# A keyed cumulative attention and a mixture-of-experts block in fp32: another source for the warm-up matmuls, weights on another queue, and a new order on all engines

## The chip, the cores and the metric

The kernel runs on one core of a Trainium2 chip. The metric is the device time of one execution in microseconds, the median of three runs. Each core has TensorE (PE, matrix products), VectorE (DVE), ScalarE (ACT), GpSimd (POOL) and SyncE (SP, which here only issues transfers). Engines run their own instruction lists in order and wait for each other through semaphores.

## The reference

Eight blocks (b) of 256 tokens (l) with 128 features (d); all in fp32.

```python
V = X @ Wv
K = exp(X @ Wk)
S = cumsum(K * V, axis=1) / (cumsum(K, axis=1) + 1e-6)
O = S * sigmoid(X @ Wq)
x1 = layernorm(X + O @ Wc)
# experts, chosen once per block from the mean over its tokens
rw = softmax(x1.mean(axis=1) @ Wr + br)          # 8 experts
w, i = top_k(rw, 2); w = softmax(w)
out = sum over the two: w_k * (gelu(x1 @ W1[i_k] + b1[i_k]) @ W2[i_k] + b2[i_k])
y = layernorm(out + x1) * gamma + beta
result = layernorm(x1 + y)
```

W1 is 128x512 for each expert, W2 512x128.

## The kernel before

Features lie on the 128 partitions for the attention, tokens for the norms. PE projects X to keys, values and queries (`project_first` for blocks 0 and 1 alone, `project_k`, `project_v`, `project_q` for pairs of blocks), ACT takes exp, copy and tanh of them out of PSUM, DVE makes the two running sums (`sum_keys`, `sum_kv`), the reciprocal (`invert_keys`), and the gated product (`gate_kv`, `attend`); POOL multiplies keys and values (`k_times_v`). `attn_out` multiplies by `wc_half`, DVE adds X (`add_x`) and takes mean and variance (`pair_stats`, `add_eps`, `negate_mean`), POOL raises the variance to -0.5 (`power`) and scales the mean (`shift_mean`), and ACT applies both (`norm1`). PE transposes x1 (`transpose_x1`), ACT copies it out with its sum (`evacuate_x1t`), PE makes the router's logits (`router`), DVE finds the two experts (`add_br`, `sort_logits`, `find_experts`), and SP reads their numbers and fetches w1, w2 and b2 of both (`fetch`). PE computes each expert's first product in two halves (`up(b, k, half)`: block, which of the two experts, half), ACT applies Gelu, PE the second product (`down`), DVE combines the two (`combine_first`, `combine_second`), and a second and third norm follow (`norm2`, `scale_gamma`, `add_x1`, `norm3`). The last block goes in two halves of 128 tokens with a square root on ACT in place of the power (`root_last`, `down_last` and the other functions with `last`).

Every block passes through buffers that are used again four blocks later, and PSUM through eight banks, so a piece of work waits for its inputs and for the reader of what it overwrites. An fp32 matmul shows as two records on PE.

The order of the work on every engine is written out as a list of calls at the end of each engine's function: PE from L398, ACT from L586, DVE from L911, POOL from L1208. An engine never skips a call that has to wait, so the place of a call in its list decides who is held up. `keep_warm(n, to)` issues n matmuls on constants; the first `WARM` stand ahead of all work, the `bridge` ones fill waits. SP issues the input loads first, in the order of L216 to L226, then the fetches, then the stores. ACT issues the three loads of the attention's weights: key weights (L495), value and query weights (L496), output weights (L497).

## Time and profile before

| | |
|---|---|
| median of three runs | 90.7 us (90.2 to 91.0) |
| profiled execution | 90.38 us |
| its span, first to last instruction | 88.6 us |
| PE, DVE, ACT, POOL busy | 80.7, 71.2, 60.7, 43.2 us |
| mean granted clock of TensorE | 0.987 |
| moved by DMA | 13.22 MB |

The profile is of one execution. Its times count from the span's start. Busy time is that in which an engine executes; PE's records overlap, so their ends are less telling than the distance between starts. The page shows each engine's busy share, the chain of work that ended last and the costliest groups of instructions; the timeline lists instructions in order of time and merges equal neighbours (x14 is a row of 14); the DMA view gives the time from an issue to its landing.

### The profile page before, as it was taken

Reading aid. Unit: us, or ns where it says so; the run is one execution under the profiler, and the core shown is the slowest. Engines: PE = TensorE matmul, PEld = TensorE weight load, DVE = VectorE, ACT = ScalarE, POOL = GpSimd, SP = SyncE. Lnnn points to the kernel's source line nnn. Section 1 sums busy time; section 2 is a strip of 40 time slices with the busy share of each in tenths; the row PEclk is TensorE's granted clock in tenths of the full one; section 3 lists DMA queues with packets and bytes.
Section 4 is the critical chain, followed back from the end, with each engine's and each line's share of the span. In section 5 each row is a group of like instructions: output and inputs, shape, how many; then the busy total and the mean of one; then the engine's idle time right before and its main releaser. Section 6 shows DMA issues by size and latency. Waiting matters only on the chain.

```text
span 88.6 us, 1988 instructions
## 1 busy us (share of the span) xinstructions
PE 80.7 (91%) x508; PEld 70.4 (79%) x508; DVE 71.2 (80%) x264; ACT 60.7 (68%) x162; POOL 43.2 (49%) x77
## 2 busy tenths in 40 slices
PE   4989999989999999999999999999999999998500
PEld 4966446468799899989989998899999989988400
DVE  1049999999999999999999968959366587398890
ACT  0524737977863697089793785986895978999730
POOL 0006061169135326661835707376868776966500
PEclk9999999999999999999999999999999999999995
DMA  1898920048608917747814987804988732120222
GB/s 28 206 370 178 317 58 0 0 116 233 185 17 198 293 42 141 255 146 209 286 43 127 246 230 246 219 15 119 258 236 251 233 101 59 56 66 0 59 63 59
DMA packets 12780, 13.22 MB, mean 149 GB/s; under 512 B 1248, under 2 KB 8288, under 8 KB 12768
## 3 DMA queue, kind: packets, MB, share of 16 engines
q1 hardware_dynamic: 12336, 12.82, 51.7%
q10 hardware_dynamic: 432, 0.26, 1.0%
q8 instruction: 4, 0.07, 0.3%
q14 instruction: 8, 0.07, 0.2%
HBM read 12.03 MB, written 1.05 MB: 148 GB/s over the span
## 4 chain that ended last, share of the span: by engine, by line
PE 61%; DVE 15%; POOL 7%; issue 6%; DMA 4%; ACT 3%; POOLq 1%; ACTq 0%; DVEq 0%
PE bank L364 27%; PE bank L379 23%; DMA wkvqc<-in_wkvqc 4%; PE bank L333 4%; PE bank L288 3%; POOL rstd L1175 2%; PE bank L344 2%; PE bank L296 2%; DVE k_inv L698 2%; DVE stats L733 2%; POOL x_b L1187 2%; DVE k_sum L693 2%; POOL shift L1181 1%; ACT x L526 1%; ACT fin L526 1%
## 5 line engine op out<-in xcount | busy, mean ns | idle before, releaser
L364 PE MATMUL bank<-x_t,w1b 128*128 128x256 f32 x128 | 31.3, 384 | 0.1
L546 ACT ACTIVATE h_t<-bank,w1b 128x256 f32<-128x256 f32 x64 | 25.9, 467 | 5.9 <-PE bank L379 3.7
L379 PEld LDWEIGHTS bank<-w,h_t 128*128 128x128 f32 x224 | 26.7, 192 | 0.5
L379 PE MATMUL bank<-w,h_t 128*128 128x128 f32 x224 | 26.9, 275 | 0.0
L364 PEld LDWEIGHTS bank<-x_t,w1b 128*128 128x128 f32 x128 | 22.8, 190 | 2.8 <-DMA w1b<-in_w1b 0.3
L1175 POOL TENSOR_TENSOR rstd<-var_eps,neg_half 128x2 f32<-128x2 f32 x22 | 17.2, 782 | 15.5 <-DVE var_eps L744 15.2
L698 DVE RECIPROCAL k_inv<-k_sum 128x256 f32<-128x256 f32 x8 | 13.9, 1744 | 0.0
L1167 POOL TENSOR_TENSOR kv<-k_exp,v_sb 128x256 f32<-128x256 f32 x8 | 6.2, 788 | 9.9 <-ACT v_sb L514 9.9
L693 DVE TENSOR_TENSOR_SCAN k_sum<-ones,k_exp 128x256 f32<-128x256 f32 x8 | 5.5, 682 | 4.3 <-ACT k_exp L509 4.3
L526 ACT ACTIVATE x<-res,shift,rstd 128x128 f32<-128x128 f32 x16 | 7.0, 485 | 2.6 <-POOL shift L1181 2.6
L1181 POOL TENSOR_TENSOR shift<-neg_mean,rstd 128x2 f32<-128x2 f32 x21 | 4.3, 209 | 8.7 <-DVE neg_mean L749 7.1
L1187 POOL TENSOR_TENSOR x_b<-x,b2c 128x256 f32<-128x256 f32 x8 | 6.0, 758 | 4.9 <-DVE b2c L814 4.9
L296 PE MATMUL bank<-xt,wkvqc 128*128 128x512 f32 x18 | 8.3, 597 | 0.0
L526 ACT ACTIVATE fin<-u,shift,rstd 128x128 f32<-128x128 f32 x14 | 6.1, 486 | 1.1 <-POOL shift L1181 1.1
L311 PEld LDWEIGHTS bank<-ones 128*128 128x128 f32 x30 | 5.2, 256 | 2.2 <-DVE neg_half L913 1.2
L311 PE MATMUL bank<-ones 128*128 128x128 f32 x30 | 5.4, 347 | 1.2 <-DVE neg_half L913 1.2
L830 DVE SCALAR_TENSOR_TENSOR y<-bank,w_top,y 128x256 f32<-128x256 f32 x7 | 3.3, 469 | 3.7 <-issue 2.4
L526 ACT ACTIVATE z<-y,shift,rstd 128x128 f32<-128x128 f32 x12 | 5.3, 486 | 1.2 <-POOL shift L1181 1.1
L1197 POOL TENSOR_TENSOR x_beta<-x,rows 128x256 f32<-128x256 f32 x8 | 5.9, 753 | 0.0
L702 DVE TENSOR_TENSOR_SCAN kv_sum<-ones,kv 128x256 f32<-128x256 f32 x8 | 5.8, 726 | 0.0
L296 PEld LDWEIGHTS bank<-xt,wkvqc 128*128 128x128 f32 x18 | 3.3, 190 | 2.9 <-issue 2.9
L333 PE MATMUL bank<-wc_half,o_t 128*128 128x128 f32 x32 | 5.3, 288 | 0.0
(65 smaller groups left out, 113.1 us busy)
## 6 DMA issues: line engine op xcount, KB each, us to landing
w1b<-in_w1b SPq DMA_DIRECT2D x16, 258.0 KB, 3.0
w<-in_w SPq DMA_DIRECT2D x16, 256.0 KB, 3.7
b<-in_b SPq DMA_DIRECT2D x16, 64.0 KB, 3.5
x_tok<-in_x SPq DMA_DIRECT2D x1, 896.0 KB, 7.5
out<-fin SPq DMA_DIRECT2D x7, 128.0 KB, 1.8
xt<-in_xt SPq DMA_DIRECT2D x3, 256.0 KB, 4.5
xt<-in_xt SPq DMA_DIRECT2D x2, 128.0 KB, 3.2
rows<-in_rows SPq DMA_DIRECT2D x1, 132.0 KB, 5.1
```

Of the source, the lines that this page charges most:

```text
L296: pe.matmul(kvq_ps[g % 2][n][:, :], wkvqc[:, n * D:(n + 1) * D], xt[:, g * GS:(g + 1) * GS], start=True, stop=True).then_inc(ready, 1)
L311: pe.matmul(to, ones[:, 0:128], ones[:, 0:D], start=True, stop=True)
L333: mm = pe.matmul(attn_ps[:, t * D:(t + 1) * D], o_t[b % R][:, t * 128:(t + 1) * 128], wc_half[:, :], start=True, stop=True)
L364: mm = pe.matmul(h_ps[k][half][:, (c % 2) * S:(c % 2 + 1) * S], w1b[s][:, c * D:(c + 1) * D], x1_t[b % R][:, :], start=True, stop=True)
L379: mm = pe.matmul(out_ps[k][:, t * D:(t + 1) * D], h_t[k][:, c, t * 128:(t + 1) * 128], w2[s][:, c, :], start=(c == 0), stop=(c == NF - 1))
L526: a = nc.scalar.activation(dst[:, t, :], src[:, t, :], ACT.Identity, bias=shift[n][b % R][:, t:t + 1], scale=rstd[n][b % R][:, t:t + 1])
L546: a = nc.scalar.activation(h_t[k][:, c, :], h_ps[k][half][:, (c % 2) * S:(c % 2 + 1) * S], ACT.Gelu, bias=w1b[TOP_K * (b % R) + k][:, F + ...
L693: nc.vector.tensor_tensor_scan(k_sum[b % R][:, :], ones[:, :], cols(k_exp, b), ATTN_EPS, ALU.mult, ALU.add).then_inc(k_sum_ok, 1)
L698: nc.vector.reciprocal(k_inv[b % R][:, :], k_sum[b % R][:, :]).then_inc(k_inv_ok, 1)
L1167: nc.gpsimd.tensor_tensor(kv[b % R][:, :], k_exp[:, b * S:(b + 1) * S], v_sb[:, b * S:(b + 1) * S], ALU.mult).then_inc(kv_ok, 1)
L1175: nc.gpsimd.tensor_tensor(rstd[n][b % R][:, :], var_eps[n][b % R][:, :], neg_half[:, :], ALU.pow).then_inc(rstd_ok[n], 1)
L1187: nc.gpsimd.tensor_tensor(x1_b2[b % R][:, :, :], x1[b % R][:, :, :], b2c[b % 2][:, :].unsqueeze(1).to_broadcast([128, NT, D]), ALU.add).th ...
```

## The change

The matmuls that only keep PE busy read a constant one of the framework, broadcast from one column, in place of the tile `ones`, so PE's wait for `ones` goes. There are six instead of seven ahead of the work, and seven instead of eight in the bridges. The value and query weights are loaded from SP's queue, second in it, instead of ACT's. The lists of calls of PE, ACT, DVE and POOL are new; each still has the same calls, apart from the bridges.

```diff
--- before.py
+++ after.py
@@ -30,7 +30,7 @@
-    WARM = 7
+    WARM = 6
...
+        one = nc.const_aps.tensor(1.0, (128, 1), F32)
...
@@ -214,6 +215,7 @@
             sp.dma_start(xt[:, 0:S], xt_d[:, 0:S]).then_inc(in_xt[0], 16)
+            sp.dma_start(wkvqc[:, D:3 * D], wkvqc_d[:, D:3 * D]).then_inc(in_vq, 16)
             sp.dma_start(xt[:, S:2 * S], xt_d[:, S:2 * S]).then_inc(in_xt[1], 16)
...
@@ -308,7 +310,7 @@
             def keep_warm(n, to):
 
                 for _ in range(n):
-                    pe.matmul(to, ones[:, 0:128], ones[:, 0:D], start=True, stop=True)
+                    pe.matmul(to, one.to_broadcast([128, 128]), one.to_broadcast([128, D]), start=True, stop=True)
...
@@ -395,89 +397,88 @@
-            pe.wait_ge(const_ok, 1)
             keep_warm(WARM, warm_ps)
             project_first(0, 0, k_in_ps)
             project_first(0, 1, v_in_ps)
+            project_first(1, 0, k_in_ps)
+            project_first(1, 1, v_in_ps)
             project_first(0, 2, q_in_ps)
-            project_first(1, 1, v_in_ps)
-            project_first(1, 0, k_in_ps)
+            project_k(1)
+            project_v(1)
+            project_k(2)
+            attn_out(0)
             project_first(1, 2, q_in_ps)
-            project_v(1)
-            project_k(1)
+            project_v(2)
+            project_v(3)
             project_q(1)
-            attn_out(0)
-            project_k(2)
+            bridge_attention(1, 2)
+            transpose_x1(0)
+            attn_out(1)
+            router(0)
             project_q(2)
             project_q(3)
             project_k(3)
-            bridge_norm(0, 2)
-            transpose_x1(0)
-            attn_out(1)
-            router(0)
-            project_v(2)
-            project_v(3)
-            bridge_norm(1, 6)
+            bridge_attention(2, 5)
             transpose_x1(1)
             attn_out(2)
             up(0, 0, 0)
             router(1)
+            up(0, 1, 0)
             up(0, 0, 1)
-            up(0, 1, 0)
             up(0, 1, 1)
+            attn_out(3)
             down(0, 0)
-            attn_out(3)
             down(0, 1)
             transpose_x1(2)
             up(1, 0, 0)
             router(2)
+            up(1, 1, 0)
+            transpose_x1(3)
             up(1, 0, 1)
-            up(1, 1, 0)
+            router(3)
             attn_out(4)
             up(1, 1, 1)
             down(1, 0)
-            transpose_x1(3)
-            down(1, 1)
-            router(3)
-            attn_out(5)
             up(2, 0, 0)
             up(2, 0, 1)
+            transpose_x1(4)
+            down(1, 1)
+            router(4)
+            attn_out(5)
             up(2, 1, 0)
             up(2, 1, 1)
+            up(3, 0, 0)
+            up(3, 0, 1)
+            up(3, 1, 0)
+            attn_out(6)
             down(2, 0)
-            transpose_x1(4)
-            up(3, 0, 0)
-            router(4)
-            up(3, 0, 1)
             transpose_x1(5)
-            up(3, 1, 0)
+            up(3, 1, 1)
             router(5)
-            attn_out(6)
-            up(3, 1, 1)
             down(2, 1)
+            up(4, 0, 0)
+            up(4, 0, 1)
             down(3, 0)
+            transpose_x1(6)
+            up(4, 1, 0)
+            router(6)
             attn_out(7)
...
@@ -493,7 +494,6 @@
             act.dma_start(wkvqc[:, 0:D], wkvqc_d[:, 0:D]).then_inc(in_k, 16)
-            act.dma_start(wkvqc[:, D:3 * D], wkvqc_d[:, D:3 * D]).then_inc(in_vq, 16)
             act.dma_start(wkvqc[:, 3 * D:4 * D], wkvqc_d[:, 3 * D:4 * D]).then_inc(in_c, 16)
...
@@ -584,101 +584,101 @@
...
             gelu(3, 1, 0)
+            router_tanh8(5)
             norm1(6)
+            router_tanh2(3)
+            router_tanh2(4)
             gelu(3, 1, 1)
             evacuate_x1t(6)
...
             gelu(7, 1, 1)
             load_sqrt()
+            root_last(1, 0)
             norm3(5)
-            root_last(1, 0)
+            root_last(1, 1)
             norm3(6)
-            root_last(1, 1)
             root_last(2, 0)
             root_last(2, 1)
...
@@ -922,226 +922,226 @@
             sum_kv(1)
             add_x(0)
             pair_stats(0, res1[0], 0, res1_ok, 1)
-            gate_kv(1)
             add_eps(0, 0)
             negate_mean(0, 0)
+            gate_kv(1)
+            invert_keys(1)
             halve_br()
-            invert_keys(1)
             attend(1)
+            sum_kv(2)
             sum_keys(2)
-            sum_kv(2)
+            add_br(0)
             add_x(1)
-            add_br(0)
             sort_logits(0)
             find_experts(0)
             pair_stats(0, res1[1], 1, res1_ok, 2)
+            gate_kv(2)
             add_eps(0, 1)
-            gate_kv(2)
             negate_mean(0, 1)
             invert_keys(2)
             attend(2)
...
             combine_first_last(0)
-            pair_stats(2, u[0], 6, u_ok, 7)
-            add_eps(2, 6)
-            negate_mean(2, 5)
             combine_second_last(0)
             pair_stats_last(1, 0, y[(B - 1) % 2], y_last_ok[0])
+            negate_mean(2, 5)
             combine_first_last(1)
+            add_eps(2, 6)
+            center_last(0)
             negate_mean(2, 6)
-            center_last(0)
             invert_root_last(1, 0)
             combine_second_last(1)
...
```

Three places in which the lists differ, as the built programs have them. First PE, from the bridge ahead of block 1's transposition to block 0's first products (`w1b0` and `w1b1` are the two experts' weights, `bank0`, `bank1` take the first's halves, `bank5`, `bank6` the second's). Before:

```order
L311 MATMUL bank4<-ones 128x128 x6
L344 MATMUL bank4<-ident,x1_1 128x128 x2
L333 MATMUL bank3<-wc_half,o_t2 128x128 x2
L364 MATMUL bank0<-x1_t0,w1b0 128x256 x2
L350 MATMUL bank4<-wr,x1_sum1 128x8
L364 MATMUL bank1<-x1_t0,w1b0 128x256 x2
L364 MATMUL bank5<-x1_t0,w1b1 128x256 x2
L364 MATMUL bank6<-x1_t0,w1b1 128x256 x2
```

Now:

```order
L313 MATMUL bank3<-const-float32-1.0 128x128 x5
L346 MATMUL bank4<-ident,x1_1 128x128 x2
L335 MATMUL bank3<-wc_half,o_t2 128x128 x2
L366 MATMUL bank0<-x1_t0,w1b0 128x256 x2
L352 MATMUL bank4<-wr,x1_sum1 128x8
L366 MATMUL bank5<-x1_t0,w1b1 128x256 x2
L366 MATMUL bank1<-x1_t0,w1b0 128x256 x2
L366 MATMUL bank6<-x1_t0,w1b1 128x256 x2
```

The second expert's first half has moved ahead of the first expert's second half, and the projections ahead of the bridge are others.

ACT, from block 0's norm to the first Gelu (`h_t`; ACT_TABLE_LOAD fetches the tables of a function). Before:

```order
L526 ACTIVATE x1_0<-res1_0,shift0_0,rstd0_0 128x128 x2
L538 ACTIVATE x1_t0,x1_sum0<-bank4 128x256
L509 ACTIVATE k_exp<-bank5 128x512
L581 ACT_TABLE_LOAD
L581 ACTIVATE gelu_warm<-ones 128x1
L520 ACTIVATE q_tanh<-bank7 128x512
L526 ACTIVATE x1_1<-res1_1,shift0_1,rstd0_1 128x128 x2
L514 COPY v_sb<-bank1 128x512
L514 COPY v_sb<-bank6 128x512
L553 ACTIVATE th8_0<-top0 128x8
L538 ACTIVATE x1_t1,x1_sum1<-bank4 128x256
L546 ACTIVATE h_t0<-bank0,w1b0 128x256 x2
```

Now:

```order
L538 ACTIVATE x1_t0,x1_sum0<-bank4 128x256
L520 ACTIVATE q_tanh<-bank7 128x512
L514 COPY v_sb<-bank1 128x512
L520 ACTIVATE q_tanh<-bank2 128x512
L520 ACTIVATE q_tanh<-bank7 128x512
L526 ACTIVATE x1_1<-res1_1,shift0_1,rstd0_1 128x128 x2
L514 COPY v_sb<-bank6 128x512
L509 ACTIVATE k_exp<-bank5 128x512
L538 ACTIVATE x1_t1,x1_sum1<-bank4 128x256
L581 ACT_TABLE_LOAD
L581 ACTIVATE gelu_warm<-ones 128x1
L546 ACTIVATE h_t0<-bank0,w1b0 128x256 x2
```

The table load has moved from ahead of block 1's norm to right before the first Gelu.

ACT, the end of the list (`fin1` is block 5's result, `fin0` block 6's). Before:

```order
L546 ACTIVATE h_t1<-bank5,w1b7 128x256 x2
L546 ACTIVATE h_t1<-bank6,w1b7 128x256 x2
L584 ACT_TABLE_LOAD
L584 ACTIVATE sqrt_warm<-ones 128x1
L526 ACTIVATE fin1<-u_1,shift2_1,rstd2_1 128x128 x2
L566 ACTIVATE last_std1_0<-last_stats1_0,eps_col 128x1
L526 ACTIVATE fin0<-u_0,shift2_2,rstd2_2 128x128 x2
L566 ACTIVATE last_std1_1<-last_stats1_1,eps_col 128x1
L566 ACTIVATE last_std2_0<-last_stats2_0,eps_col 128x1
L566 ACTIVATE last_std2_1<-last_stats2_1,eps_col 128x1
```

Now:

```order
L546 ACTIVATE h_t1<-bank5,w1b7 128x256 x2
L546 ACTIVATE h_t1<-bank6,w1b7 128x256 x2
L584 ACT_TABLE_LOAD
L584 ACTIVATE sqrt_warm<-ones 128x1
L566 ACTIVATE last_std1_0<-last_stats1_0,eps_col 128x1
L526 ACTIVATE fin1<-u_1,shift2_1,rstd2_1 128x128 x2
L566 ACTIVATE last_std1_1<-last_stats1_1,eps_col 128x1
L526 ACTIVATE fin0<-u_0,shift2_2,rstd2_2 128x128 x2
L566 ACTIVATE last_std2_0<-last_stats2_0,eps_col 128x1
L566 ACTIVATE last_std2_1<-last_stats2_1,eps_col 128x1
```

Each root of the last block's second norm has moved ahead of one of the two norms that write a result.

## Rows read from the trace of the kernel before

**Rows 1.** Page, sections 1 and 2: engines, then busy tenths in 40 slices of 2.2 us.
```profile
PE 80.7 (91%) x508; PEld 70.4 (79%) x508; DVE 71.2 (80%) x264; ACT 60.7 (68%) x162; POOL 43.2 (49%) x77
...
PE   4989999989999999999999999999999999998500
...
DVE  1049999999999999999999968959366587398890
```

**Rows 2.** Timeline of PE (start, duration, engine, line, operation, count, idle before).
```profile
1.20 3.31 PE L311 MATMUL bank<-ones 128*128 128x128 f32 x14 [1.20 <-DVE neg_half L913]
...
4.34 0.60 PE L288 MATMUL bank<-xt,wkvqc 128*128 128x256 f32 x2
...
19.61 0.44 PE L344 MATMUL bank<-ident,x 128*128 128x128 f32 x2 [0.40 <-ACT x L526]
...
21.62 2.99 PE L364 MATMUL bank<-x_t,w1b 128*128 128x256 f32 x12
...
28.47 0.38 PE L344 MATMUL bank<-ident,x 128*128 128x128 f32 x2
...
57.00 0.38 PE L344 MATMUL bank<-ident,x 128*128 128x128 f32 x2
57.44 1.10 PE L364 MATMUL bank<-x_t,w1b 128*128 128x256 f32 x4
```

**Rows 3.** Chain that ended last: start us, us, what.
```profile
20.78 0.86 PE bank L364 x4
...
24.61 1.78 PE bank L379 x16
```

**Rows 4.** First loads, windows of the DMA view: KB each, us to landing.
```profile
wkvqc<-in_wkvqc ACTq DMA_DIRECT2D x1, 64.0 KB, 2.9
...
xt<-in_xt SPq DMA_DIRECT2D x1, 128.0 KB, 3.7
...
wkvqc<-in_wkvqc ACTq DMA_DIRECT2D x1, 128.0 KB, 3.9
...
wkvqc<-in_wkvqc ACTq DMA_DIRECT2D x1, 64.0 KB, 4.6
```

**Rows 5.** Timeline of DVE.
```profile
6.26 0.23 DVE L721 TENSOR_SCALAR wc_half<-wkvqc 128x128 f32<-128x128 f32 x1
...
8.06 1.08 DVE L702 TENSOR_TENSOR_SCAN kv_sum<-ones,kv 128x256 f32<-128x256 f32 x1
...
16.64 0.09 DVE L766 MATCH_VALUE_LOAD top_i<-top,logits 128x8 f32 x1
...
85.75 0.35 DVE L908 TENSOR_SCALAR fin<-u,last_stats,last_rstd 128x128 f32<-128x128 f32 x1
```

**Rows 6.** Timeline of the issues on SP.
```profile
17.86 1.46 SPq L239 DMA_DIRECT2D w1b<-in_w1b  x2
...
82.53 0.37 SPq L250 DMA_DIRECT2D out<-fin  x1
```

**Rows 7.** DMA view, windows of 0.7 us or less: second fetches of `w1b`, us to landing.
```profile
w1b<-in_w1b SPq DMA_DIRECT2D x1, 258.0 KB, 3.6
...
w1b<-in_w1b SPq DMA_DIRECT2D x1, 258.0 KB, 3.2
...
w1b<-in_w1b SPq DMA_DIRECT2D x1, 258.0 KB, 4.2
```

**Rows 8.** Timeline of ACT.
```profile
81.63 0.88 ACT L526 ACTIVATE fin<-u,shift,rstd 128x128 f32<-128x128 f32 x2 [0.18 <-POOL shift L1181]
```

**Rows 9.** DMA view, window 82 to 83 us: the store of block 5.
```profile
out<-fin SPq DMA_DIRECT2D x1, 128.0 KB, 2.7
```

**Rows 10.** Page, sections 5 and 6: count, busy us, mean ns; KB, us to landing.
```profile
L1175 POOL TENSOR_TENSOR rstd<-var_eps,neg_half 128x2 f32<-128x2 f32 x22 | 17.2, 782 | 15.5 <-DVE var_eps L744 15.2
...
L702 DVE TENSOR_TENSOR_SCAN kv_sum<-ones,kv 128x256 f32<-128x256 f32 x8 | 5.8, 726 | 0.0
...
out<-fin SPq DMA_DIRECT2D x7, 128.0 KB, 1.8
```

More of the change, by code:

```diff
@@ L586, in _ @@
             exp_k(0)
-            tanh_q(0)
             copy_v(0)
@@ L605, in _ @@
+            evacuate_x1t(1)
+            load_gelu()
+            gelu(0, 0, 0)
             router_tanh8(0)
-            evacuate_x1t(1)
-            gelu(0, 0, 0)
             gelu(0, 0, 1)
+            router_tanh8(1)
             gelu(0, 1, 0)
             gelu(0, 1, 1)
-            router_tanh8(1)
+            norm1(2)
             router_tanh2(0)
-            norm1(2)
             evacuate_x1t(2)
+            norm1(3)
             gelu(1, 0, 0)
+            router_tanh8(2)
+            evacuate_x1t(3)
@@ L616, in _ @@
+            gelu(1, 1, 0)
             gelu(1, 0, 1)
-            router_tanh8(2)
             router_tanh2(1)
-            gelu(1, 1, 0)
-            norm1(3)
             gelu(1, 1, 1)
-            evacuate_x1t(3)
+            norm1(4)
+            evacuate_x1t(4)
+            gelu(2, 0, 0)
+            gelu(2, 0, 1)
             router_tanh8(3)
-            gelu(2, 0, 0)
+            gelu(2, 1, 0)
+            gelu(2, 1, 1)
+            norm2(0)
             router_tanh2(2)
-            gelu(2, 0, 1)
@@ L954, in _ @@
-            find_experts(1)
+            add_eps(0, 2)
             exp_sum_inverse(0)
-            add_eps(0, 2)
-            attend(3)
-            exp_gap(0)
+            negate_mean(0, 2)
+            add_x(3)
+            pair_stats(0, res1[3], 3, res1_ok, 4)
+            negate_mean(0, 3)
+            exp_denominator(1)
+            add_eps(0, 3)
             sum_kv(4)
-            sum_keys(4)
-            exp_denominator(1)
+            invert_keys(4)
+            gate_kv(4)
             top_weights(0)
-            negate_mean(0, 2)
@@ L964, in _ @@
             exp_inverse(1)
+            add_br(2)
+            exp_sum(1)
             weigh_b2(0)
-            gate_kv(4)
-            add_x(3)
+            sort_logits(2)
+            find_experts(2)
             sum_b2(0)
-            exp_sum(1)
-            invert_keys(4)
-            pair_stats(0, res1[3], 3, res1_ok, 4)
-            add_br(2)
             attend(4)
-            sort_logits(2)
-            exp_gap(1)
-            add_eps(0, 3)
-            exp_sum_inverse(1)
-            combine_first(0)
@@ L996, in _ @@
+            gate_kv(6)
+            add_x(5)
+            invert_keys(6)
+            pair_stats(0, res1[1], 5, res1_ok, 6)
+            add_br(4)
+            exp_denominator(3)
+            negate_mean(1, 0)
+            negate_mean(0, 5)
+            add_eps(0, 5)
+            attend(6)
+            sort_logits(4)
             combine_first(1)
-            add_br(3)
-            pair_stats(0, res1[0], 4, res1_ok, 5)
-            sort_logits(3)
             exp_gap(2)
-            add_eps(0, 4)
@@ L1002, in _ @@
-            find_experts(3)
-            add_eps(1, 0)
-            sum_keys(6)
-            add_x(5)
-            negate_mean(0, 4)
-            sum_kv(6)
+            find_experts(4)
             combine_second(1)
+            add_x1(0)
+            add_x(6)
+            pair_stats(1, y[1], 1, y_ok, 2)
+            sum_kv(7)
             top_weights(2)
+            pair_stats(2, u[0], 0, u_ok, 1)
+            exp_inverse(3)
             weigh_b2(2)
-            pair_stats(1, y[1], 1, y_ok, 2)
@@ L1035, in _ @@
+            exp_gap(3)
+            exp_gap(4)
+            negate_mean(0, 6)
+            combine_second(2)
+            exp_sum_inverse(4)
+            sort_logits(5)
+            pair_stats(1, y[0], 2, y_ok, 3)
+            invert_keys(7)
+            find_experts(5)
+            negate_mean(1, 1)
+            top_weights(3)
+            negate_mean(1, 2)
             gate_kv(7)
-            sort_logits(5)
+            top_weights(4)
+            add_eps(1, 2)
+            weigh_b2(3)
             attend(7)
-            exp_inverse(3)
```

339 lines of the change are left out of this document (156 added, 183 removed).

## The prediction

> **What bounds the kernel now.** I read the page's table of engines first: TensorE (PE) is busy 91% of the span, and nothing else comes near it except VectorE (DVE). The page's 40 slices say where: PE's digit is 9 in every slice from the tenth to the 36th, 20 to 80 us, so no other engine can give more there than PE's own small gaps. DVE shows 9 up to the 23rd slice, 51 us, so it is a close second for the first half [rows 1]. The timeline of PE shows that every group follows the last until the end: the waits it names after 20 us are tenths [rows 2]. The chain gives the unit prices: half an expert's first product (`up`) 0.86 us, a second product (`down`) 1.78 us [rows 3]. So the time has three parts. Before about 20 us PE waits for block 0 and 1 to pass through DVE, POOL and ACT: the last thing it waits for is block 1's norm on ACT, ahead of the transposition at 19.61 [rows 2]. From there to 83.1 us PE is the bound. Then 5.5 us of small instructions of DVE and the last store close the span.
>
> **What each part of the change does.** Times "before" are those of the trace, "now" are mine.
>
> *Warm-up.* PE starts on `ones` at 1.20, when DVE has written it. The constant one is written by POOL ahead of the block, so PE's start falls between 0.75 (the first issue of another engine) and 1.20; I take 0.85. The 14 records of 7 warm matmuls take 3.14 us, 0.224 each, twice the 0.111 of the same shape in the chain's `down`, so PE ran at 1.2 GHz, and it rose to 2.4 about when the first projection began [rows 2, 3]. Six matmuls take 2.7 us and end at 3.55. The key weights land at 0.74 + 2.9 = 3.64 [rows 4] on a queue that is not touched, so the first projection moves from 4.34 to 3.8. Its product leaves 0.2 us earlier if PE is still at 1.2 GHz then, 0.5 if not. I take 0.2.
>
> By the Trainium skill ("TensorE: Matmul & The Clock Gate", Part 1) the moment of the rise is not tied to the kernel's start and differs from run to run, so an earlier first matmul need not bring an earlier rise. By the row alone, 3.14 us after the first matmul, the rise would come at 4.0 and this term would be nearer 0.5.
>
> *Queues.* Value and query weights take the second place on SP's queue. The second transfer there, of the same 128 KB, takes 3.7 us from its issue at 1.20, to 4.9; on ACT's queue the weights took 3.9, from 1.17 to 5.1 [rows 4]. So value comes 0.2 us earlier, which nobody needs: the scan that reads it is queued behind the reciprocal of the keys. Everything behind it on SP is issued 0.46 us later. The second block's columns then land near 5.4, which is when PE asks for them; the rest has more slack. The output weights move up on ACT's queue. They landed at 1.67 + 4.6 = 6.27 and DVE's halving of them started at 6.26, right behind the landing and 0.1 after the key scan ended [rows 4, 5]; now they land by 5.1 and that 0.1 goes.
>
> *The front's order.* The first value scan took 1.08 us [rows 5] where the mean of the eight is 0.73 [rows 10]. POOL multiplies block 1's keys and values at that time; now this product waits for a later projection and may overlap less. I take 0.2, between 0 and 0.35. With 0.2 and 0.1 from above DVE has block 0's attention 0.5 us earlier. `add_eps(0)` now goes ahead of `gate_kv(1)`, 0.3 us more for block 0's norm. On PE `router(0)` stands behind `attn_out(1)`, which waits for DVE; I get 15.0 for it against 15.7, `find_experts(0)` at 16.0 against 16.64 [rows 5], and the first expert fetch at 17.2 against 17.86 [rows 6]. For block 1 `gate_kv(2)` (0.35) is now ahead of `add_eps(1)`, so its transposition gains only 0.3: 19.3 against 19.61. One warm matmul less in the bridges lies inside that wait and costs nothing; without the wait it would be 0.22 us.
>
> *Where this gain goes.* `up(0, 1, 0)` is now ahead of `up(0, 0, 1)`. It needs the second expert's weights, which were issued 1.12 us after the first's (two issues in 1.46 us, the second of 0.34) [rows 6] and took 3.6 us (3.2 and 4.2 are in the trace too) [rows 7]. Now: 17.2 + 1.12 + 3.6 = 21.9. PE would be there at 21.2, waits 0.7, and three `up` pieces stand behind it where two did. Before, they landed at 17.86 + 1.12 + 3.6 = 22.6, and PE waited for them too: its twelve records at 21.62 took 0.25 more than 12 x 0.216 [rows 2]. From its weights to the transposition of block 2 there were 1.73 + 0.45 + 3.57 = 5.8 us, now 2.59 + 0.45 + 3.57 = 6.6 (0.45 is `attn_out(3)`). That gives 21.95 + 6.6 = 28.6 against 28.47 [rows 2]; with 3.2 us it is 28.2, with 4.2 it is 29.2. I take +0.1.
>
> ScalarE (ACT) loads the table for Gelu no longer in the idle stretch ahead of block 1's norm but right before the first Gelu, at 20.7 to 22.0 by my walk. The first Gelus end near 24.6, PE needs them at 25.0: hidden, with 0.4 us of cover; without it, up to 0.8 us.
>
> *The middle.* The products are the same. What a better order can take back is PE's small gaps from 28.5 to 78.8, most of it at 57.00, where two records of 0.11 are followed by the next at 57.44 [rows 2], 0.22 lost, and some hundredths after each router: 0.35 at most. Against it, transpositions come much earlier: that of block 4 now stands behind block 2's first two `up` pieces instead of behind its first `down`. Behind block 2's transposition come 6 `up`, a `down`, an attention product, two routers and two transpositions, 8.1 us, so PE is there at 36.7. `attn_out(4)` ends at 32.4, DVE gets to `add_x(4)` at 32.9, and with 0.4 for it, 0.4 for the stats, 0.7 for a key scan and 0.4 for small ones the power is released at 34.8; it takes 0.8 in the mean [rows 10], and up to 1.2 beside a busy DVE; with the shift and the two halves of the norm x1 is there at 37.1, a wait of 0.4. A second such place is `up(4, 1, 0)`: it waits for `gelu(3, 1, 1)`, which on ACT stands behind `router_tanh8(5)`, `norm1(6)` and two small router calls; I get 0.4 there, within the error of a walk that long. Taking 0.35 off and putting half of the 0.8 on leaves 0; the bounds are -0.35 and +0.8.
>
> *The tail.* `norm3(5)` moves behind `root_last(1, 0)`, and its mean behind the last block's stats: it starts at 82.6 instead of 81.63 [rows 8]. Its store was issued at 82.53 [rows 6] and landed 2.7 us later [rows 9], at 85.2, half a microsecond before `finish_last(0)` at 85.75 [rows 5], which waits for it. Now it is issued at 83.55: with the median of 1.8 us [rows 10] it lands at 85.35, in time; with 2.7 at 86.25, and the end slips by 0.5. I take 0, bounds 0 and +0.5.
>
> *Sum.* The profiled execution took 90.38 us around a span of 88.6. Front +0.1, middle 0, tail 0: 90.5. The median of the runs shown is 90.7 (90.2 to 91.0), 0.3 above the profiled one; I leave that 0.3 to the range. A measurement of this kernel tells about 1%, 0.9 us, from no change, so this is **no change**.
>
> **Rivals.**
> *The front's gain is kept.* The fetch goes earlier by 0.8 instead of 0.65, the pair of weights takes 3.2, and the clock has risen when the keys are projected (0.3 more): 16.8 + 1.12 + 3.2 + 6.65 puts block 2's transposition at 27.8, 0.7 ahead, and the middle gives its 0.35: 90.38 - 1.05 = 89.3. For it: DVE has 0.3 us less to wait for in many places when all starts earlier, and my walk's coincidences may be slack in truth. Against: the second expert's weights cannot land earlier than the router lets them.
> *Block 4 and 6 come too late.* DVE is the queue on which all x1 hang, and it has no idle slice from 9 to 51 us [rows 1]; its 256-column reciprocals sit between the instructions that PE waits for. The point from which it decides is x1 of block 4 after 36.7. If DVE is 0.5 us later there than I have it, PE waits 0.9 at block 4 and some 0.5 at `up(4, 1, 0)`: 90.5 + 1.4 = 91.9, slower. Against it: the front starts 0.5 us earlier and DVE with it.
> *The clock rises late.* PE now pauses between the keys (done near 4.7) and the values (4.9 to 5.0), and before the keys. If the rise missed the first five projections, ten records at twice 0.216 us add 2.1 us to PE, of which about 1.5 reaches block 0's attention: 90.5 + 1.5 = 92.0. Before, the rise came near 4.34 over an unbroken stretch [rows 2]; the pauses are tenths, so I give it little.
> *Warm-up does not start earlier.* PE's first instruction may need as long as it did. Then six matmuls end at 3.9 and the first term loses 0.1: no other result.
>
> **Chances.** Forecast with its bounds 0.51, gain kept 0.29, late blocks 0.14, late clock 0.06. Faster by over 1% 0.29, within 1% 0.51, slower 0.20. The predicted time is the forecast's, 90.5; its own range is 89.8 (-0.3 for the weights, -0.35 for the middle) to 91.5 (two of the three upper bounds of 0.7, 0.8 and 0.5 hardly fall together). The range for all of them takes in most of the gain and the nearer slow cases: 89.2 to 91.6.
>
> **What will show it.** The first matmul record at 0.85 and a first projection at 3.8; the router's first fetch near 17.2; PE waiting on `w1b` for 0.5 us or more near 21.5; block 2 transposed at 28.2 to 29.2; a wait of PE for ACT's x1 near 36.7; Gelu of block 3 and PE near 53; the store of block 5 landing before or after the last but one DVE instruction. I am wrong if PE passes 21.5 without a wait, or if its gaps after 30 us sum to more than 1 us.

## Result: 93.24 us, 2.6% slower, and the profile after

The changed kernel takes 93.24 us (median of 10 runs, 92.69 to 95.37) against 90.9 (90.2 to 91.59) for the kernel before on the same chip: a ratio of 1.026, 95% interval 1.022 to 1.030. All ratios here leave out runs in a slower state, over 1.5% above the fastest of the same kernel, as the one of 95.37 is. Its profiled execution took 93.0 us around a span of 91.2; before it was 90.38 and 88.6. So 2.6 us were added to the profiled execution, where I had forecast +0.1 and a range up to 91.6. The forecast of no change was wrong.

The page of the changed kernel, engines, then busy tenths in 40 slices (2.28 us each here), then three of the costliest groups:

```profile
PE 81.2 (89%) x504; PEld 70.1 (77%) x504; DVE 72.6 (80%) x264; ACT 60.7 (67%) x162; POOL 43.6 (48%) x77
...
PE   6899799986999899999999999999999959998500
...
DVE  1069999999999999999979999938593092389991
...
L526 ACT ACTIVATE fin<-u,shift,rstd 128x128 f32<-128x128 f32 x14 | 6.1, 485 | 2.5 <-DMA out<-fin 1.9
...
L858 DVE TENSOR_TENSOR u<-zg,x_beta 128x256 f32<-128x256 f32 x6 | 2.5, 423 | 4.6 <-ACT fin L526 3.6
```

PE's busy time is the same within 0.5 us, so PE waits more. Where its digits were 9 from the tenth slice to the 36th [rows 1], there is now a 6 in the tenth (20.5 to 22.8 us), an 8 in the 14th (29.6 to 31.9) and a 5 in the 33rd (73.0 to 75.2). DVE, with no digit under 3 from the third slice to the 39th before [rows 1], reads 0 in the 32nd (70.7 to 73.0). The last two rows name it: ACT's third norm (the one that writes a result) waited 1.9 us for a store of results, and DVE 3.6 us for that norm.

The timeline of PE (start, duration, engine, line, operation, output and inputs, count, idle time before and what ended it):

```profile
0.79 2.90 PE L313 MATMUL bank<-const-float32-1.0 128*128 128x128 f32 x12 [0.79 <-PEq L1306]
4.00 2.55 PE L290 MATMUL bank<-xt,wkvqc 128*128 128x256 f32 x10 [0.31 <-DMA wkvqc<-in_wkvqc]
...
19.34 0.44 PE L346 MATMUL bank<-ident,x 128*128 128x128 f32 x2
...
21.49 0.28 PE L352 MATMUL bank<-wr,x_sum 128*128 128x8 f32 x2
22.47 2.86 PE L366 MATMUL bank<-x_t,w1b 128*128 128x256 f32 x12 [0.69 <-DMA w1b<-in_w1b]
...
29.18 0.38 PE L346 MATMUL bank<-ident,x 128*128 128x128 f32 x2
...
30.82 1.13 PE L366 MATMUL bank<-x_t,w1b 128*128 128x256 f32 x4 [0.28 <-DMA w1b<-in_w1b]
...
53.79 0.38 PE L346 MATMUL bank<-ident,x 128*128 128x128 f32 x2
54.31 1.10 PE L366 MATMUL bank<-x_t,w1b 128*128 128x256 f32 x4
...
71.42 1.95 PE L381 MATMUL bank<-w,h_t 128*128 128x128 f32 x16
74.41 1.96 PE L366 MATMUL bank<-x_t,w1b 128*128 128x256 f32 x8 [1.04 <-ACT h_t L546]
...
82.80 2.92 PE L396 MATMUL bank<-w,h_t 128*128 128x128 f32 x24 [0.24 <-ACT h_t L546]
```

I take as a gap the time from one group's start to the next, less 0.216 us for each record of 256 columns, 0.111 for each of 128 and 0.07 for each of the router's. Against the kernel before, PE loses 0.71 us until block 2 is transposed (29.18 against 28.47 [rows 2]), then 1.9 us until its last group, which starts at 82.80 where it had started at 80.19. Of these 1.9, 1.2 is the gap ahead of 74.41 (16 records cost 1.78, and 2.99 passed) and 0.4 the one between the router's product at 30.26 and 30.82. The gap ahead of 54.31 is 0.3, but before there was one of 0.2 ahead of 57.44 [rows 2], so it adds 0.1; the other 0.2 is spread over gaps of about a tenth. The first of DVE's two last `fin` starts at 88.37 instead of 85.75 [rows 5], again 2.6 later. Everything was lost ahead of PE's last group, nothing behind it.

**The largest piece.** ACT's timeline, then that of the issues on SP, then the chain of waits (start, us, what), all of the changed kernel:

```profile
71.75 0.88 ACT L526 ACTIVATE fin<-u,shift,rstd 128x128 f32<-128x128 f32 x2 [1.94 <-DMA out<-fin]
...
72.72 1.54 ACT L546 ACTIVATE h_t<-bank,w1b 128x256 f32<-128x256 f32 x4
```
```profile
64.35 1.43 SPq L241 DMA_DIRECT2D w1b<-in_w1b  x2
...
68.28 4.75 SPq L252 DMA_DIRECT2D out<-fin  x3
```
```profile
68.28 3.45 DMA out<-fin
72.15 0.48 ACT fin L526
...
73.44 0.83 ACT h_t L546 x2
74.41 1.96 PE bank L366 x8
```

The instruction at 71.75 is `norm3(2)`. It writes `fin[0]`, the same buffer as block 0's result, and so waits for `store(0)`. Block 0's result was written from 58.1 to 58.9 us (the first two of L526's records with `fin`), but on SP its store stands behind `fetch(7)`, whose first issue waits for the eighth router until 64.35. The store is issued at 68.28, runs beside that fetch's last transfers and takes 3.45 us to land, where 1.8 is the median. Behind `norm3(2)` on ACT stand the Gelus of block 6, and behind these PE.

In the kernel before the store was just as late. Its issues on SP, the DMA view at 68.3 to 68.6 us, and ACT, all of the kernel before:

```profile
68.47 0.95 SPq L250 DMA_DIRECT2D out<-fin  x2
```
```profile
out<-fin SPq DMA_DIRECT2D x1, 128.0 KB, 3.4
```
```profile
72.59 0.88 ACT L526 ACTIVATE fin<-u,shift,rstd 128x128 f32<-128x128 f32 x2 [0.49 <-POOL shift L1181]
```

The store landed at 68.47 + 3.4 = 71.87. But there `norm3(2)` stood behind three Gelus of block 6, waited last for its mean from POOL, and started at 72.59: the wait for the store existed with 0.7 us of slack, and no row names it. The new order puts `norm3(2)` ahead of `gelu(6, 0, 0)`, where it is ready at about 69.8.

**The front.** DVE's timeline of the changed kernel, then POOL's:

```profile
5.95 0.69 DVE L721 TENSOR_SCALAR wc_half<-wkvqc 128x128 f32<-128x128 f32 x1
...
16.30 0.09 DVE L766 MATCH_VALUE_LOAD top_i<-top,logits 128x8 f32 x1
...
17.25 1.75 DVE L698 RECIPROCAL k_inv<-k_sum 128x256 f32<-128x256 f32 x1
19.09 0.93 DVE L716 TENSOR_TENSOR o_t<-kv_gate,k_inv 128x256 f32<-128x256 f32 x1
19.94 1.21 DVE L693 TENSOR_TENSOR_SCAN k_sum<-ones,k_exp 128x256 f32<-128x256 f32 x1
21.07 1.14 DVE L702 TENSOR_TENSOR_SCAN kv_sum<-ones,kv 128x256 f32<-128x256 f32 x1
...
24.98 0.09 DVE L766 MATCH_VALUE_LOAD top_i<-top,logits 128x8 f32 x1
```
```profile
18.33 1.41 POOL L1167 TENSOR_TENSOR kv<-k_exp,v_sb 128x256 f32<-128x256 f32 x2
19.70 1.97 POOL L1197 TENSOR_TENSOR x_beta<-x,rows 128x256 f32<-128x256 f32 x2
```

From 19.1 to 22.2 us three DVE instructions take 0.93, 1.21 and 1.14 us. Undisturbed they take 0.42, 0.68 and 0.68, and at 15 us of this same trace the two scans do. Each one runs beside POOL's products and additions of 256 columns, and starts after one of these; the new order has moved the two additions (`add_beta(0)` and `(1)`, with `x_beta` as output) from about 35 us to this place. The reciprocal at 17.25, which reads one tile and has POOL's product beside it from 18.33, keeps its 1.75 us. The Trainium skill ("SBUF — State Buffer", section "Who interferes with whom") has it that a DVE instruction with two SBUF inputs contends with a GpSimd instruction that reads SBUF, while one with a single input, outside the modes that use both ports, does not. The trace agrees in both halves: 0.51, 0.53 and 0.46 us more for the three, nothing for the reciprocal.

### The profile page after: what moved, and what is told of

Same layout as the page of the kernel before. It is cut to its first block, busy times and chain, and to the rows that moved or that the text cites. A ratio compares the mean times of both kernels' runs of the same rounds, so it can differ in the third digit from the quotient of the medians.

```text
span 91.2 us, 1980 instructions
## 1 busy us (share of the span) xinstructions
PE 81.2 (89%) x504; PEld 70.1 (77%) x504; DVE 72.6 (80%) x264; ACT 60.7 (67%) x162; POOL 43.6 (48%) x77
## 4 chain that ended last, share of the span: by engine, by line
DVE 31%; PE 30%; DMA 11%; issue 10%; ACT 6%; SPq 5%; POOL 3%; DVEq 0%; ACTq 0%; POOLq 0%
PE bank L366 14%; PE bank L381 12%; DVE k_inv L698 6%; DMA w1b<-in_w1b 4%; DMA out<-fin 4%; DMA wkvqc<-in_wkvqc 3%; DVE k_sum L693 3%; DVE kv_sum L702 3%; ACT h_t L546 2%; SPq L240 2%; DVE stats L733 2%; PE bank L335 2%; DVE res L727 2%; DVE o_t L716 2%; ACT fin L526 2%
## 5 line engine op out<-in xcount | busy, mean ns | idle before, releaser
L1175 POOL TENSOR_TENSOR rstd<-var_eps,neg_half 128x2 f32<-128x2 f32 x22 | 16.6, 754 | 25.1 <-DVE var_eps L744 24.8
L526 ACT ACTIVATE x<-res,shift,rstd 128x128 f32<-128x128 f32 x16 | 7.0, 485 | 4.6 <-POOL shift L1181 4.6
L1187 POOL TENSOR_TENSOR x_b<-x,b2c 128x256 f32<-128x256 f32 x8 | 6.7, 834 | 6.4 <-DVE b2c L814 6.4
L1167 POOL TENSOR_TENSOR kv<-k_exp,v_sb 128x256 f32<-128x256 f32 x8 | 5.7, 726 | 5.7 <-ACT v_sb L514 5.4
L526 ACT ACTIVATE fin<-u,shift,rstd 128x128 f32<-128x128 f32 x14 | 6.1, 485 | 2.5 <-DMA out<-fin 1.9
L526 ACT ACTIVATE z<-y,shift,rstd 128x128 f32<-128x128 f32 x12 | 5.3, 490 | 2.5 <-POOL shift L1181 2.5
L1197 POOL TENSOR_TENSOR x_beta<-x,rows 128x256 f32<-128x256 f32 x8 | 6.6, 844 | 0.0
L858 DVE TENSOR_TENSOR u<-zg,x_beta 128x256 f32<-128x256 f32 x6 | 2.5, 423 | 4.6 <-ACT fin L526 3.6
L335 PEld LDWEIGHTS bank<-wc_half,o_t 128*128 128x128 f32 x32 | 4.3, 191 | 2.2 <-DVE o_t L716 2.0
L313 PEld LDWEIGHTS bank<-const-float32-1.0 128*128 128x128 f32 x26 | 4.5, 255 | 1.7 <-issue 1.7
```

What stands on the lines that cost most here:

```text
L335: mm = pe.matmul(attn_ps[:, t * D:(t + 1) * D], o_t[b % R][:, t * 128:(t + 1) * 128], wc_half[:, :], start=True, stop=True)
L526: a = nc.scalar.activation(dst[:, t, :], src[:, t, :], ACT.Identity, bias=shift[n][b % R][:, t:t + 1], scale=rstd[n][b % R][:, t:t + 1])
L1175: nc.gpsimd.tensor_tensor(rstd[n][b % R][:, :], var_eps[n][b % R][:, :], neg_half[:, :], ALU.pow).then_inc(rstd_ok[n], 1)
L1187: nc.gpsimd.tensor_tensor(x1_b2[b % R][:, :, :], x1[b % R][:, :, :], b2c[b % 2][:, :].unsqueeze(1).to_broadcast([128, NT, D]), ALU.add).th ...
L1197: nc.gpsimd.tensor_tensor(x1_beta[b % R][:, :, :], x1[b % R][:, :, :], beta_row.unsqueeze(1).to_broadcast([128, NT, D]), ALU.add).then_inc ...
```

## Experiments

Two theories stood at the start, one for each place. **S**: the store's buffer costs 1.2 us. **C**: POOL beside DVE, with the up-weights of block 0 and 1, costs most of the rest in the front. The rival to both is that the new order is slower in many small places. Each ratio is that of the kernel's runs to those of the kernel before on the same chip. The runs were made on three chips, so kernels are best compared by their ratios.

### Four result buffers

```
-        fin = [sb(f"fin{p}", [128, NT, D]) for p in range(2)]
+        fin = [sb(f"fin{p}", [128, NT, D]) for p in range(R)]
...
-                if b >= 2:
-                    act.wait_ge(out_dma[b % 2], 16 * (b // 2))
+                if b >= R:
+                    act.wait_ge(out_dma[b % R], 16 * (b // R))
```

(R is 4; the stores, their semaphores and the last block's wait likewise.)

> The changed kernel with four result buffers (fin) instead of two; nothing else. Theory S (a store behind the fetches): in the changed kernel norm3(2) stood on ACT for 1.94 us until the store of block 0 had landed at 71.7 us, and that store can only be issued when SP is through the last fetch at 67.9; the Gelu of block 6 and PE (1.04 us idle, 1.2 us between the groups at 71.42 and 74.41) wait behind it. With four buffers norm3(2) waits for no store: 1.0 to 1.2 us faster than the changed kernel, so about 92.0 to 92.2, ratio to the kernel before about 1.013. Rival D (DVE is late as a whole, the store only the last of several): another wait takes its place and 0 to 0.4 us is gained, ratio 1.021 or more.

Measured: 91.96 us, ratio 1.0147 (1.0105 to 1.0190), 1.3 us less than the changed kernel took and 1.1% by the ratios. ACT's timeline, then PE's, of this kernel:

```profile
69.62 0.86 ACT L527 ACTIVATE fin<-u,shift,rstd 128x128 f32<-128x128 f32 x2
```
```profile
71.33 1.95 PE L382 MATMUL bank<-w,h_t 128*128 128x128 f32 x16
73.11 1.89 PE L367 MATMUL bank<-x_t,w1b 128*128 128x256 f32 x8
```

`norm3(2)` starts at 69.62, and PE goes from one group to the next in 1.78 us. S holds, at its full price. The wait ahead of 30.82, of which S says nothing, is gone in this trace too; the run with the additions moved takes that up.

### The store one step earlier

```
-            fetch(7)
             store(0)
+            fetch(7)
```

> The changed kernel with one step moved on SP: the store of block 0 stands ahead of the last fetch instead of behind it; still two result buffers. In the changed kernel's trace block 0's result is written at 58.1 us, its store is issued at 68.28 and landed near 71.7, and the third norm of block 2 waits 1.94 us for it, with PE 1.2 us idle behind. Theory S (the wait is made by the store's place in SP's order, not by the number of buffers or the DMA itself): the store is issued by 63 us, nothing waits for it, and the time falls as with four buffers, to 91.8 to 92.2 us, PE's wait before 74 us gone. Rival (the last fetch, now behind a store, or the store's own traffic costs as much as it frees, or four buffers helped in another way): 92.8 to 93.4 us.

Measured: 92.25 us, ratio 1.0142 (1.0085 to 1.0198), on the ratio the same as four buffers. SP's issues, then ACT:

```profile
64.47 0.43 SPq L252 DMA_DIRECT2D out<-fin  x1
65.80 1.46 SPq L241 DMA_DIRECT2D w1b<-in_w1b  x2
```
```profile
69.76 0.86 ACT L526 ACTIVATE fin<-u,shift,rstd 128x128 f32<-128x128 f32 x2
```

The store is issued at 64.47, 1.5 us later than I expected, because SP was still held in the fetch before; it landed 2.9 us later, ahead of the norm by 2.4 us. The last fetch went out 1.5 us later and nobody missed it. So the wait came from the store's place on SP. One line takes back as much as two more buffers do.

### POOL's two additions back behind the product of block 5

```
             k_times_v(4)
-            add_beta(0)
-            add_beta(1)
...
             k_times_v(5)
+            add_beta(0)
+            add_beta(1)
```

(`k_times_v(5)` is POOL's product for block 5. Some expectations call it that of half 5.)

> The changed kernel with POOL's add_beta(0) and add_beta(1) moved back from behind k_times_v(4) to behind k_times_v(5), so out of the stretch from 19.7 to 21.7 us. Theory C (two engines on one path to SBUF): beside these adds DVE's attend(2), sum_keys(3) and sum_kv(3) took 0.93, 1.21 and 1.14 us instead of 0.42, 0.68 and 0.68. Out of there they take 0.4, 0.7 and 0.7, find_experts(1) comes 1.2 to 1.5 us earlier than 24.98, and PE's wait for the second w1b of block 1 near 30.3 (0.4 us) goes: 0.4 to 0.9 us faster than the changed kernel. Rival: the three instructions are slow because of what they wait for or of ACT; then their durations stay, and the time too.

Measured: 92.86 us, ratio 1.0248 (1.0207 to 1.0288), which the runs can't tell from the changed kernel. DVE's timeline:

```profile
19.26 0.93 DVE L716 TENSOR_TENSOR o_t<-kv_gate,k_inv 128x256 f32<-128x256 f32 x1
20.11 0.68 DVE L693 TENSOR_TENSOR_SCAN k_sum<-ones,k_exp 128x256 f32<-128x256 f32 x1
20.71 0.66 DVE L702 TENSOR_TENSOR_SCAN kv_sum<-ones,kv 128x256 f32<-128x256 f32 x1
```

The two scans are back at 0.68 and 0.66; `o_t` at 19.26 keeps its 0.93, as it runs beside POOL's product, which stayed. The second router ends 0.84 us earlier (24.14 against 24.98), and PE's wait for block 1's second weights is gone. The contention is shown.

Two things stand against a price for it. First, that wait is gone with four buffers alone too, where the additions are in place and the second router is as late (24.96): there the transfer of block 1's second weights took 3.3 us, against 3.7 in the changed kernel. So the late router made the wait possible, and the transfer decided it. Second, nothing is left of it at 40 us. DVE's attention for block 5 and then PE's product with it (`attn_out(5)`), in the changed kernel, and that product with four buffers:

```profile
39.62 0.41 DVE L716 TENSOR_TENSOR o_t<-kv_gate,k_inv 128x256 f32<-128x256 f32 x1
```
```profile
40.08 0.71 PE L335 MATMUL bank<-wc_half,o_t 128*128 128x128 f32 x4
```
```profile
40.01 0.71 PE L336 MATMUL bank<-wc_half,o_t 128*128 128x128 f32 x4
```

With the additions moved the product also starts at 40.08. In all three it starts 0.05 to 0.06 us after DVE's `o_t` has ended. In the changed kernel PE gets there at the same moment; in the other two, which did not wait at 30.8, it gets there 0.2 us earlier and stands. DVE is a second limit up to 40 us, and PE's wait for the weights lay inside it.

### The up half (0, 0, 1) ahead of (0, 1, 0) again

```
-            up(0, 1, 0)
             up(0, 0, 1)
+            up(0, 1, 0)
```

> The changed kernel with up(0, 0, 1) ahead of up(0, 1, 0) again on PE. Theory F (front): PE stood 0.7 us and more for the second w1b of block 0 (22.42); with the order of before it has 0.86 us of work meanwhile, and block 2 is transposed at 28.4 to 28.6 instead of 29.18. Local gain 0.7 us. Whether it reaches the end depends: if the later waits for block 1's w1b and for the store stay where they are, PE gains nothing at 30.8, as w1b of block 1 lands at 30.78 in any case; I expect 0 to 0.3 us in the time. If PE's own sum of work decides (rival), 0.7.

Measured: 93.25 us, ratio 1.0275 (1.0231 to 1.0320): no gain. PE then goes on at 21.9 and stops behind these pieces, 0.47 us for the attention of block 3, which DVE had delivered late. Block 2 is transposed at 29.34 (29.18 in the changed kernel). One wait was exchanged for another.

### Buffers and additions, with and without the swap

The edits are those above, put together.

> The changed kernel with four result buffers and the two beta additions moved back, but without the swapped up half: between the buffers alone (91.96 us) and all three (91.43). Theory C (the swap pays only once POOL's additions no longer delay o_t; of itself the move of the additions gives a tenth or two): 91.7 to 91.95, and the swap is worth .3 to .5 us on top although it was worth nothing alone. Rival (the additions' move carries the whole .5 us and the swap nothing): 91.3 to 91.55.

> The changed kernel with three edits together: four result buffers (alone: 91.96 us), the two beta additions of POOL moved back behind its product of half 5 (alone 92.86), and the up half (0,0,1) ahead of (0,1,0) on PE (alone 93.25). Theory C (POOL's additions delay DVE's o_t, for which the moved half then waited .47 us, so the swap can pay only with the additions gone): about 91.96 less .4 to .7 for the wait for the second up-weights, 91.2 to 91.6. Rival (the three are independent, only the buffers count, the swap exchanges one wait for another): 91.8 to 92.1. Above 92.2 neither holds.

Measured: 91.7 us, ratio 1.0090 (1.0047 to 1.0134) without the swap, and 91.43 us, ratio 1.0066 (1.0031 to 1.0101) with it. PE without the swap, then with it:

```profile
22.41 2.86 PE L367 MATMUL bank<-x_t,w1b 128*128 128x256 f32 x12 [0.84 <-DMA w1b<-in_w1b]
```
```profile
21.83 2.84 PE L367 MATMUL bank<-x_t,w1b 128*128 128x256 f32 x12
...
30.18 1.13 PE L367 MATMUL bank<-x_t,w1b 128*128 128x256 f32 x4 [0.29 <-DMA w1b<-in_w1b]
```

In the trace the swap now does what it should: the 0.84 us ahead of 22.41 are gone, and block 2 is transposed at 28.52 instead of 29.12, as early as in the kernel before (28.47 [rows 2]). But a third of a microsecond returns eight microseconds later as the wait for block 1's weights, this time with an early router (24.17) and a transfer of 3.9 us. At 40 us PE again stands 0.2 us for DVE's attention of block 5, and is 0.2 us ahead of where it was without the swap (39.78 against 39.97). By the times the two kernels are 0.2% apart with overlapping intervals. That the three edits together take 1.9% off the changed kernel is shown; that the swap pays only without the additions is seen in the traces and not settled by the times.

### The price of the additions by itself

The kernel before, with `add_beta(0)` and `(1)` moved ahead to behind `k_times_v(3)`. That is one product ahead of their place in the changed kernel, where they stand behind `k_times_v(4)`.

> The kernel before with POOL's two beta additions moved ahead, to where the changed kernel has them (behind the product of half 3). Theory C (POOL's additions beside DVE's scans lengthen these from .68 to 1.14 us or more, which delays the attention of half 3 and the second router): DVE's two-input instructions at 20 to 23 us take 1.1 us instead of .68, some .5 to .9 us more on DVE; on PE, which has work of block 0's up halves there, .1 to .4 us, 90.8 to 91.2. Rival (contention is real but wholly covered): DVE's durations as said, 90.6 to 90.8. No longer durations: contention isn't what lengthened them in the changed kernel.

Measured: 91.3 us, ratio 1.0019 (0.9967 to 1.0071). DVE, then POOL:

```profile
19.85 0.70 DVE L716 TENSOR_TENSOR o_t<-kv_gate,k_inv 128x256 f32<-128x256 f32 x1
20.48 1.21 DVE L693 TENSOR_TENSOR_SCAN k_sum<-ones,k_exp 128x256 f32<-128x256 f32 x1
```
```profile
19.54 1.59 POOL L1197 TENSOR_TENSOR x_beta<-x,rows 128x256 f32<-128x256 f32 x2
```

The durations came as both theories said: the scan beside the additions takes 1.21 us instead of 0.68, `o_t` 0.70 instead of 0.42. The time did not rise by anything the runs can tell; a cost up to 0.7% is not excluded. So this part of C holds as a mechanism, and in the old order its price is within what the runs can't tell.

### The new order with the old start, and the new start on the old order

The first kernel below is the changed one with warm-ups on `ones`, seven rounds, and value and query weights on ACT's queue. The second is the kernel before with the three edits of the new start. The third adds four result buffers to the second.

> The changed kernel's order with the start of the kernel before: warm-ups read the memset ones, seven instead of six rounds, value and query weights on ACT's queue. On the order of the kernel before the new start gained .86 us (89.82 against 90.68). If the two parts add, this takes 94.0 to 94.2 us. If the start's gain is lost in the new order (there the first projections are followed by waits for o_t and for the second up-weights, which a start .3 us earlier does not move), 93.1 to 93.5. If the new start hurts in the new order (values wanted earlier than they land), 92.4 to 93.0.

> The kernel before, its order on all engines kept, with the other parts of the change: constant one, WARM 6, value and query weights second on SP's queue. Theory: the first projection comes 0.3 us earlier (weights and columns land near 3.9 in the changed kernel's trace), the clock rises at 4.3 as in both traces, output weights early. The chain of DVE gains 0.1 to 0.3: ratio 0.997 to 1.000. Rival Q: the columns of block 1 and of the later groups on SP land up to 1 us later (6.5, 7.7, 8.6 instead of 6.0, 7.1, 7.8 us) and hold up the projections: ratio 1.003 to 1.01.

> The order of the kernel before with the new start (alone 89.82 us) and four result buffers. In the trace of before nothing waits for a store of results, so the buffers should be worth nothing there: 89.7 to 90.0 us. If four buffers help of themselves (another layout, fewer waits on the DMA semaphores), 88.6 to 89.4, as with the changed kernel's 1.3 us. Its profile also shows the new start on the old order: the first projection at 4.0 against 4.34 us, and where PE's .3 to .9 us are then kept.

Measured: 93.49 us, ratio 1.0296 (1.0240 to 1.0353), for the order alone. The start alone takes 89.82 us, ratio 0.9900 (0.9858 to 0.9942), with the buffers 90.21 us, 0.9916 (0.9876 to 0.9956). So the order by itself costs 3.0%, and the start by itself gives back 1.0%, of which about 0.4% is left in the new order (1.0296 to 1.0256, intervals overlapping). Four buffers are worth nothing where nothing waits for them, so what they gave the changed kernel was the wait alone. The start on the old order, with or without the buffers, is faster than both kernels. I had expected 0.1 to 0.3 us of it, and it gave 0.9.

### The start's two halves

Each is an edit of the kernel before: the constant one and six rounds; or only value and query weights on SP's queue.

> The kernel before with the constant one and six warm-up rounds, the value and query weights left on ACT's queue. Whole new start: .6 to .9 us faster than before (89.82 and 90.21 against 90.7). If the gain comes from the earlier and shorter warm-up: 89.9 to 90.2 here and nothing from the queue. If it comes from the queue (key weights no longer share ACT's queue with the value weights): 90.6 to 90.8 here.

> The kernel before with the value and query weights issued on SP's queue, behind the first half of x, and the old warm-up on ones. If the new start's gain is the warm-up's: 90.6 to 91.0 here, as value weights then land later (4.9 instead of 3.9 was feared; 4.14 was seen) and x later. If it is the queue's: 89.9 to 90.3.

Measured: 90.8 us, ratio 0.9964 (0.9913 to 1.0016), and 90.97 us, ratio 1.0011 (0.9960 to 1.0062). PE with the constant alone, with the queue alone, and with both (and four buffers):

```profile
3.94 0.83 PE L289 MATMUL bank<-xt,wkvqc 128*128 128x256 f32 x2 [0.26 <-DMA wkvqc<-in_wkvqc]
5.25 2.40 PE L289 MATMUL bank<-xt,wkvqc 128*128 128x256 f32 x10 [0.48 <-DMA wkvqc<-in_wkvqc]
```
```profile
4.35 2.92 PE L289 MATMUL bank<-xt,wkvqc 128*128 128x256 f32 x12
```
```profile
4.00 3.47 PE L291 MATMUL bank<-xt,wkvqc 128*128 128x256 f32 x12 [0.32 <-DMA wkvqc<-in_wkvqc]
```

Neither half gives the 0.9% of both. With the constant alone PE projects the keys 0.4 us earlier and then waits for the value weights until 5.25, as before; with the queue alone the value weights are there (they land at 4.2, against 5.1 before, and not later, as I had feared), but the warm-up ends only at 4.35. This would explain a gain that needs both halves, but the traces do not bear it out. Block 0 is transposed at 14.66 with the constant alone, as before, at 14.29 with the queue alone, and only at 14.49 with both, because the first twelve records took 3.47 us there instead of 2.92. The kernel with the earliest front has no gain in time. The intervals of a half and of the whole also nearly touch or overlap, and they are from different chips. So where the gain of the whole start arises, and whether it needs both halves, stays open.

## Why the prediction was wrong, step by step

- *Warm-up.* PE started at 0.79 (forecast 0.85). The first projection began at 4.00 and not at 3.8, since the key weights took 3.1 us to land, not 2.9. The key scan began at 5.34 against 5.47 in the trace of before, so 0.13 where I took 0.2. That PE ran at 1.2 GHz until then rests on the 0.224 us of a record alone: the granted clock stands at 1.00 from the start in both traces.
- *Queues.* Value weights landed at 4.14 (forecast 4.9) and the second block's columns at 4.95 (5.4). The prediction held that nobody needs the value weights earlier, but they brought POOL's first product from 7.18 to 5.80. The output weights came early, but the 0.1 us I credited turned into a loss: the halving of them went from 0.23 us [rows 5] to 0.69, because that product (0.75 us from 5.80) now ran beside it.
- *The front's order.* `find_experts(0)` at 16.30 (forecast 16.0, before 16.64), the fetch at 17.51 (17.2), block 1 transposed at 19.34 (19.3). That is half of the gain I expected at the router, and nearly all of it at block 1.
- *Where this gain goes.* The mechanism came as written: PE waited 0.69 us (forecast 0.7) for the second expert's weights. They landed at 22.42 instead of 21.9, 0.3 from the fetch and 0.2 from a transfer of 3.8 us instead of 3.6. Block 2 was transposed at 29.18, not 28.6: this term was +0.1 and measured +0.71, at the end of its own bound of 29.2. The exchanged `up` halves on PE and POOL's additions account for it together: without both, block 2 is transposed at 28.52. The Gelu table load took 20.63 to 21.91 and hid, as said.
- *The middle* is the step that failed: 0, with bounds -0.35 and +0.8, measured +1.9. Of the two waits it named, that at block 4 did not come (transposed at 37.92, no wait), and that at `up(4, 1, 0)` did, 0.3 for 0.4. That last one had a counterpart of 0.2 before, so it adds 0.1. Two it did not name: `norm3(2)` behind `store(0)`, 1.2 us, and block 1's second weights, 0.4. For the latter the second router ended at 24.98 (24.30 before), behind DVE instructions slowed by POOL, and the transfer took 3.7 us; without this wait DVE's attention of block 5 would have held PE at the same 40.1 us. I had walked PE, DVE, ACT and SP for data, and not for buffers that come free. Both facts needed for the largest piece were at hand: the store's landing in the trace of before, 0.7 us ahead of the norm that may not start without it, and the norm's new place in the code. Four buffers, and the store's earlier place, each took this piece away. The sign that I had set, over 1 us of gaps after 30 us, came with 2.9 us, but it was badly drawn: the kernel before has 1.3 by the same count.
- *The tail.* As predicted: block 5's store landed at 88.24, 0.13 us before `fin` at 88.37; its cost was 0.
- The *rivals*. The one on the slow side, block 4 and 6 too late, gave 91.9 by waits of 0.9 at block 4 and 0.5 at `up(4, 1, 0)`, and these measured 0 and 0.3. Its premise, that DVE is the queue to watch, holds in part: DVE's attention of block 5 comes no earlier than PE at 40 us. *The clock rises late* did not decide here: ten records took 2.55 us against 2.16 at full pace.

The pieces add up. The buffer wait is 1.1% (1.0256 to 1.0147 or 1.0142). Additions and swap, on top, are 0.8% (to 1.0066), though either of them alone gave the changed kernel nothing (1.0248 and 1.0275). From there to the old order with the same start (0.9916) 1.5% remain, some 1.3 us. In the two profiled executions the last PE group starts 1.3 us apart as well: 0.3 until block 2 is transposed, 0.4 ahead of 30.18 in the trace above, 0.2 ahead of `attn_out(5)` at 39.78, which waits for DVE, and the rest in gaps of about a tenth. No experiment took these one by one, nor what keeps DVE at 40 us, so their causes stay open. Of the loss of 2.6%, some two fifths (1.1) are thus an effect of one line's place on SP and a third (0.8) of three lines in the front; the 1.5% beside them, less the start's gain that hides a part of it, is not taken apart: the rival of many small places is not excluded there.

## What to carry to other kernels

When an order changes, walk the waits that release buffers as well as those that bring data: list each with its slack in the trace of before, and compare it with how far the waiting instruction moves ahead. A wait with 0.7 us of slack is in no list of waits and in no chain. A store that stands on an in-order queue behind a fetch with a late condition of its own is late by that condition, so put it ahead of the fetch. Where an order and a start are changed at once, time each alone: here a gain of 1% lay under a loss of 3%.

## What the runs showed of the hardware

- POOL, when its instruction starts first, lengthens DVE's by some half a microsecond: a scan of 256 columns took 1.21 us instead of 0.68, a product 0.93 instead of 0.42, a halving of 128 columns 0.69 instead of 0.23 or 0.20. Where DVE's scan started first it kept its length and POOL's product grew: in the kernel before, 0.66 us for the scan at 10.66 and 0.95 instead of 0.73 for the product at 10.89. The halving reads one tile, so a single input was not enough to escape; the reciprocals (1.72 to 1.75 us in every place) did. The Trainium skill ("SBUF — State Buffer", section "Who interferes with whom") counts `tensor_scalar` among the operations that can take both ports, and says that who is first holds them for the whole instruction; the 0.46 us added here are no more than the 0.60 that POOL's product still had to run, so they fit.
- The pace of the first projections differs between traces with the same start, with the granted clock shown as 1.00 in each. Ten records of them took 2.55 us in the changed kernel, and in the one with the earlier store:

```profile
3.96 3.77 PE L290 MATMUL bank<-xt,wkvqc 128*128 128x256 f32 x10 [0.27 <-DMA wkvqc<-in_wkvqc]
```

  Still, block 0 was transposed there only 0.13 us later than in the changed kernel (14.39 against 14.26). In that order the slack behind the first projections covers most of what a late pace costs.
- A result's store of 128 KB took 3.45 us right behind a fetch, and 1.8 in the median.
